# A graph layer's ending and loading: fewer, longer transfers, and the output written over x

**Trace summary.** How to read it: one execution, slowest core, us unless ns; L and a number is a source line. 1 busy time by engine, 2 the same in 40 slices (tenths; PEclk the granted TensorE clock), 3 DMA queues, 4 the chain that set the end, 5 groups by cost and what they waited for, 6 DMA issues and landing times.

```text
span 647.8 us, 6290 instructions
## 1 busy us (share of the span) xinstructions
PE 505.6 (78%) x2906; PEld 215.9 (33%) x2906; DVE 39.8 (6%) x48; ACT 37.8 (6%) x56; POOL 0.7 (0%) x6
## 2 busy tenths in 40 slices
PE   0286988786879788876978788797689787997796
PEld 0032333333334333332433333233234233322255
DVE  4910000000000000000000000000000000000000
ACT  0000010001001000100000010001001000100001
POOL 0000000000000000000000000000000000000000
PEclk9997989889889889989899989798989798999999
DMA  9999999999999999999999999999999999999995
GB/s 356 437 435 434 435 420 419 437 435 443 438 431 429 419 434 437 440 437 428 425 428 440 437 437 431 425 425 440 441 434 437 416 431 427 426 430 424 432 420 226
DMA packets 11962, 274.90 MB, mean 424 GB/s; under 512 B 1584, under 2 KB 2992, under 8 KB 4784
## 3 DMA queue, kind: packets, MB, share of 16 engines
q1 hardware_dynamic: 10224, 272.63, 97.9%
q10 hardware_dynamic: 1728, 2.10, 0.9%
HBM read 272.63 MB, written 2.10 MB: 424 GB/s over the span
## 4 chain that ended last, share of the span: by engine, by line
DMA 72%; PE 27%; SPq 1%; issue 0%; ACT 0%; DVE 0%
DMA adj_ring<-adj_tiles 61%; PE acc L177 25%; DMA adj_ring<-adj_wide 5%; DMA adj_ring<-adj_single 5%; PE acc L199 1%; SPq L128 0%; SPq L129 0%; PE z L185 0%; PE z L191 0%; PE z L207 0%; SPq L136 0%; SPq L131 0%; ACT sq L282 0%; ACT std L285 0%; DVE y L318 0%
## 5 line engine op out<-in xcount | busy, mean ns | idle before, releaser
L177 PE MATMUL acc<-adj_ring,xd 128*64 128x384 f32 (+1 forms) x2560 | 473.1, 530 | 135.8 <-DMA adj_ring<-adj_tiles 126.8
L177 PEld LDWEIGHTS acc<-adj_ring,xd 128*64 128x64 f32 x2560 | 189.8, 146 | 413.0 <-issue 249.7
L306 DVE TENSOR_REDUCE sq_sum<-sq 128x6 f32<-128x384 f32 (+1 forms) x10 | 5.7, 566 | 574.0 <-ACT sq L268 574.0
L266 ACT COPY aggT<-acc 128x384 f32<-128x384 f32 (+1 forms) x10 | 4.9, 490 | 420.0 <-PE acc L177 420.0
L266 ACT ACT_TABLE_LOAD x9 | 11.5, 1283 | 161.1 <-DMA out<-y 160.0
L199 PE MATMUL acc<-adj_ring,xd 128*64 128x128 f32 x248 | 15.0, 276 | 1.9 <-DMA adj_ring<-adj_single 1.9
L199 PEld LDWEIGHTS acc<-adj_ring,xd 128*64 128x64 f32 x248 | 13.3, 137 | 4.0 <-DMA adj_ring<-adj_single 3.6
L271 ACT ACT_TABLE_LOAD x9 | 11.5, 1283 | 0.2
L185 PE MATMUL z<-xc,ident 128*128 (+1 forms) x20 | 9.3, 549 | 1.2 <-DMA adj_ring<-adj_wide 1.2
L191 PEld LDWEIGHTS z<-ident,aggT 128*128 128x128 f32 x62 | 7.7, 191 | 3.3 <-ACT aggT L266 3.2
L191 PE MATMUL z<-ident,aggT 128*128 128x128 f32 x62 | 8.7, 277 | 0.0
(11 more groups left out here) (20 smaller groups left out, 8.9 us busy)
## 6 DMA issues: line engine op xcount, KB each, us to landing
adj_ring<-adj_tiles SPq DMA_DIRECT2D x36, 6144.0 KB, 32.3
adj_ring<-adj_wide SPq DMA_DIRECT2D x16, 2048.0 KB, 31.8
adj_ring<-adj_single SPq DMA_DIRECT2D x2, 1536.0 KB, 38.5
xd<-u SPq DMA_DIRECT2D x4, 512.0 KB, 7.2
xc<-x SPq DMA_DIRECT2D x4, 512.0 KB, 7.9
out<-y ACTq DMA_DIRECT2D x9, 192.0 KB, 18.5
adj_ring<-adj_single SPq DMA_DIRECT2D x1, 1152.0 KB, 34.8
adj_ring<-adj_single SPq DMA_DIRECT2D x1, 1024.0 KB, 36.8
```

The lines of the kernel that those rows point to most:

```text
L177: last = nc.tensor.matmul(acc[h * D:(h + 1) * D, 0:width], xd[:, first + b, :], adj_ring[:, col:col + width], start=(first + b == 0), stop ...
L266: nc.scalar.copy(aggT[:, 0:width], acc[:, 0:width]).then_inc(acc_copied, 1)
L306: nc.vector.tensor_reduce(sq_sum[:, 0:cb], sq[:, 0:cb], AX.X, ALU.add).then_inc(sq_summed, 1)
```

**Timings so far.**

| what | value |
|---|---|
| time of the profiled execution | 649.56 us |
| span in its profile | 647.8 us |
| busy: TensorE, weight loads, VectorE, ScalarE | 505.6, 215.9, 39.8, 37.8 us |
| chain that ended last: DMA, TensorE | 72%, 27% of the span |
| moved by DMA | 274.90 MB, 424 GB/s over the span |
| looped loads (36, 6144 KB each), issue to landing | 32.3 us |
| wide loads (16, 2048 KB each), issue to landing | 31.8 us |
| stores of looped sections (9, 192 KB each), issue to landing | 18.5 us |
| mask and product on VectorE, four parts each | 2.8 and 4.9 us |
| last quarter's mask starts, centered xd is ready | 14.52 us, 25.4 us |

**Computes.**

```python
# x: 8192 x 64, adj: 8192 x 8192, u: 8192 x 64, all float32
keep = (u >= 0.1).astype(x.dtype)
x_drop = x * keep / 0.9
x = _layernorm(x + jnp.matmul(adj, x_drop), axis=-1)   # over the 64 features, eps 1e-5
```

**Change tried.** u and x come in one load each (16 KB a partition) and are masked and multiplied whole. The looped sections' output is written over the rows of x that they have used up, and one store takes all nine sections, after the last of them; the wide section's output goes there too. The wide section is loaded in 8 loads of 12, 12, 12, 8, 8, 4, 4 and 4 column blocks (4 KB a partition each) instead of 16 of 4, and the ring's places for all last loads are laid out one behind the other. In the last single section only the final load of 2 blocks is multiplied directly into z1 (before, the last two loads were), and the folded aggregate is added behind it.

```diff
-WIDE_TB = 4
-WIDE_TILES = ROWS // WIDE_TB
+WIDE_LOADS = [12, 12, 12, 8, 8, 4, 4, 4]
...
-DIRECT = [0, 2]
+DIRECT = [0, 1]
...
+def last_places():
+    widths = [b * 2 * WIDE for b in WIDE_LOADS] + [b * P for loads in SINGLE_LOADS for b in loads]
+    taken = [(s * SLOT, (s + 1) * SLOT, MAIN - SLOTS + s + 1) for s in range(SLOTS)]
+    places = []
+    at = 0
+    for n, width in enumerate(widths):
+        if at + width > SLOTS * SLOT:
+            at = 0
+        used = max(count for first, end, count in taken if first < at + width and at < end)
+        places.append((at, width, used))
+        taken.append((at, at + width, MAIN + n + 1))
+        at += width
+    return places
...
-            for i in range(XPARTS):
-                part = slice(i * XB * D, (i + 1) * XB * D)
-                sp.dma_start(xd_flat[:, part], u_rows[:, part]).then_inc(x_loaded[i], 16)
-                sp.dma_start(xc_flat[:, part], x_rows[:, part]).then_inc(x_loaded[i], 16)
+            sp.dma_start(xd_flat[:, :], u_rows[:, :]).then_inc(u_loaded, 16)
+            sp.dma_start(xc_flat[:, :], x_rows[:, :]).then_inc(x_loaded, 16)
...
+            for n, (at, width, used) in enumerate(LAST):
+                sp.wait_ge(tile_used, used)
+                sp.dma_start(adj_ring[:, at:at + width],
+                             adj_last[first:first + P * width].rearrange("(p c) -> p c", p=P)
+                             ).then_inc(last_loaded[n], 16)
+                first += P * width
...
-            for k, blocks in enumerate(SINGLE_LOADS[1][moved:]):
-                if k == DIRECT[1] - 1:
-                    fold_back(pe, 1)
-                pe.wait_ge(last_loaded[n % PLACES], (n // PLACES + 1) * 16)
-                last = multiply_direct(pe, 1, n % PLACES * PLACE, blocks, first)
-                first += blocks
-                n += 1
-            last.then_inc(z1_ready, 1)
+            pe.wait_ge(last_loaded[n], 16)
+            multiply_direct(pe, 1, LAST[n][0], SINGLE_LOADS[1][-1], first)
+            fold_back(pe, 1).then_inc(z1_ready, 1)
...
-            act.wait_ge(z_begin, section + 2)
-            act.dma_start(out_rows[:, bass.ds(row0 * D, cb * D)],
-                          y[:, 0:cb].rearrange("p b d -> p (b d)")).then_inc(out_stored, 16)
...
             with act.Fori(0, LOOPED) as g:
-                act_section(act, g, (g + 1) * TILES, g * CB, HALF)
-                act.wait_ge(out_stored, (g + 1) * 16)
-            act_section(act, LOOPED, MAIN + WIDE_TILES, WIDE_ROW0, WIDE)
+                act_section(act, g, (g + 1) * TILES, HALF)
+            act.wait_ge(z_begin, LOOPED + 1)
+            act.dma_start(out_rows[:, 0:WIDE_ROW0 * D], xc_flat[:, 0:WIDE_ROW0 * D]).then_inc(out_stored, 16)
+            act_section(act, LOOPED, MAIN + len(WIDE_LOADS), WIDE)
+            act.wait_ge(z_begin, LOOPED + 2)
+            act.dma_start(out_rows[:, WIDE_ROW0 * D:SINGLE_ROW[0] * D],
+                          xc_flat[:, WIDE_ROW0 * D:SINGLE_ROW[0] * D]).then_inc(wide_stored, 16)
...
-            nc.vector.tensor_tensor(y[:, 0:cb], z[:, 0:cb * D].rearrange("p (b d) -> p b d", d=D),
+            nc.vector.tensor_tensor(xc_flat[:, bass.ds(row0 * D, cb * D)].rearrange("p (b d) -> p b d", d=D),
+                                    z[:, 0:cb * D].rearrange("p (b d) -> p b d", d=D),
                                     rstd[:, 0:cb].unsqueeze(2).to_broadcast([P, cb, D]),
                                     ALU.mult).then_inc(z_begin, 1)
...
-            for i in range(XPARTS):
-                part = slice(i * XB * D, (i + 1) * XB * D)
-                dve.wait_ge(x_loaded[i], 32)
-                nc.vector.tensor_scalar(xd_flat[:, part], xd_flat[:, part], P_DROP, 1.0 / (1.0 - P_DROP),
-                                        ALU.is_ge, ALU.mult).then_inc(mask_ready, 1)
-                dve.wait_ge(mask_ready, i + 1)
-                nc.vector.tensor_tensor(xd_flat[:, part], xc_flat[:, part], xd_flat[:, part],
-                                        ALU.mult).then_inc(dropped, 1)
+            dve.wait_ge(u_loaded, 16)
+            nc.vector.tensor_scalar(xd_flat[:, :], xd_flat[:, :], P_DROP, 1.0 / (1.0 - P_DROP),
+                                    ALU.is_ge, ALU.mult).then_inc(mask_ready, 1)
+            dve.wait_ge(mask_ready, 1)
+            dve.wait_ge(x_loaded, 16)
+            nc.vector.tensor_tensor(xd_flat[:, :], xc_flat[:, :], xd_flat[:, :], ALU.mult).then_inc(dropped, 1)
```

More of the change, by code:

```diff
@@ L27, with build @@
 WIDE_ROW0 = LOOPED * CB
-WIDE_TB = 4
-WIDE_TILES = ROWS // WIDE_TB
-PLACE = WIDE_TB * 2 * WIDE
-PLACES = SLOTS * SLOT // PLACE
-CUT = SLOT // PLACE
+WIDE_LOADS = [12, 12, 12, 8, 8, 4, 4, 4]
 SINGLE_ROW = [WIDE_ROW0 + WIDE_CB, WIDE_ROW0 + WIDE_CB + 1]
 SINGLE_LOADS = [[24, 24, 16], [18, 14, 10, 8, 6, 4, 2, 2]]
-DIRECT = [0, 2]
-LOADS = [MAIN + WIDE_TILES, MAIN + WIDE_TILES + len(SINGLE_LOADS[0])]
-XPARTS = 4
-XB = ROWS // XPARTS
+DIRECT = [0, 1]
+LOADS = [MAIN + len(WIDE_LOADS), MAIN + len(WIDE_LOADS) + len(SINGLE_LOADS[0])]
 P_DROP = 0.1
 EPS = 1e-5
-def build(nc, x, adj_tiles, adj_wide, adj_single, u, out):
+def last_places():
[11 more added lines that the diff above has]
+    return places
+LAST = last_places()
+def build(nc, x, adj_tiles, adj_last, u, out):
     f32 = mybir.dt.float32
@@ L80, in build @@
         rstd = sb("rstd", [P, WIDE_CB])
-        y = sb("y", [P, WIDE_CB, D])
         aggT1 = [sb(f"aggT1_{i}", [P, P]) for i in range(2)]
@@ L91, in build @@
         z1 = [bank(f"z1_{i}") for i in range(2)]
-        x_loaded = [sem(f"x_loaded{i}") for i in range(XPARTS)]
+        u_loaded = sem("u_loaded")
+        x_loaded = sem("x_loaded")
         adj_loaded = [sem(f"adj_loaded{i}") for i in range(SLOTS)]
-        last_loaded = [sem(f"last_loaded{i}") for i in range(PLACES)]
+        last_loaded = [sem(f"last_loaded{i}") for i in range(len(LAST))]
         tile_used = sem("tile_used")
@@ L119, in build @@
         out_stored = sem("out_stored")
+        wide_stored = sem("wide_stored")
         last_stored = sem("last_stored")
@@ L137, in _ @@
                                  adj_tiles[r * SLOTS + s]).then_inc(adj_loaded[s], 16)
[L139 to L151, removed]
-                n += 1
-            first = 0
[L154 to L163, removed]
+            first = 0
+            for n, (at, width, used) in enumerate(LAST):
[4 more added lines that the diff above has]
+                first += P * width
         @block.gpsimd
@@ L206, in multiply_direct @@
             for b in range(blocks):
-                last = nc.tensor.matmul(z1[i][:, 0:D], adj_ring[:, at + b * P:at + (b + 1) * P], xd[:, first + b, :],
-                                        start=False, stop=(first + b == ROWS - 1))
-            return last
+                nc.tensor.matmul(z1[i][:, 0:D], adj_ring[:, at + b * P:at + (b + 1) * P], xd[:, first + b, :],
+                                 start=False, stop=False)
         def fold_back(pe, i):
             pe.wait_ge(acc1_copied, i + 1)
-            return nc.tensor.matmul(z1[i][:, 0:D], aggT1[i][:, :], fold[:, :], start=False, stop=(DIRECT[i] == 0))
+            return nc.tensor.matmul(z1[i][:, 0:D], aggT1[i][:, :], fold[:, :], start=False, stop=True)
         @block.tensor
@@ L230, in _ @@
             n = 0
-            for t in range(WIDE_TILES):
-                pe.wait_ge(last_loaded[n % PLACES], (n // PLACES + 1) * 16)
-                if t == WIDE_TILES - 2:
+            first = 0
+            for blocks in WIDE_LOADS:
+                pe.wait_ge(last_loaded[n], 16)
+                if n == len(WIDE_LOADS) - 2:
                     start_z(pe, LOOPED, WIDE_ROW0, WIDE)
@@ L236, in _ @@
                         nc.tensor.matmul(z1[i][:, 0:D], ident[:, :], xc[:, SINGLE_ROW[i], :], start=True, stop=False)
-                multiply(pe, n % PLACES * PLACE, WIDE_TB, t * WIDE_TB, WIDE)
+                multiply(pe, LAST[n][0], blocks, first, WIDE)
+                first += blocks
                 n += 1
@@ L243, in _ @@
                 for k, blocks in enumerate(SINGLE_LOADS[i][:moved]):
-                    pe.wait_ge(last_loaded[n % PLACES], (n // PLACES + 1) * 16)
-                    multiply_single(pe, i, n % PLACES * PLACE, blocks, first, end)
+                    pe.wait_ge(last_loaded[n], 16)
+                    multiply_single(pe, i, LAST[n][0], blocks, first, end)
                     first += blocks
@@ L253, in _, with act_section @@
                             fold_back(pe, 0).then_inc(z1_ready, 1)
-            for k, blocks in enumerate(SINGLE_LOADS[1][moved:]):
-                if k == DIRECT[1] - 1:
-                    fold_back(pe, 1)
-                pe.wait_ge(last_loaded[n % PLACES], (n // PLACES + 1) * 16)
-                last = multiply_direct(pe, 1, n % PLACES * PLACE, blocks, first)
-                first += blocks
-                n += 1
-            last.then_inc(z1_ready, 1)
-        def act_section(act, section, loads, row0, width):
+            pe.wait_ge(last_loaded[n], 16)
```

(40 more changed lines are left out.)

**Effect.** New time over old: 0.9972, so close to no change.

The changed kernel takes 647.56 us, the median of 8 runs (647.30 to 647.95), against 649.36 us (649.19 to 649.77, 8 runs) for the kernel before: 1.80 us less, a ratio of 0.9972 with a 95% interval of 0.9963 to 0.9981. Three of the eight runs of before (649.59, 649.68 and 649.77) match those whose median is the 649.68 us given at the start; the other five alone have a median of 649.25 us, by which the gain would be 1.69 us. The profiled executions are 647.95 and 649.56 us, their spans 646.2 and 647.8 us.

The account below looks back on a forecast made before the run. The prediction took DMA traffic to bound the kernel, so the same bytes must pass sooner or the ends shorten. Its terms, 1.0 + 0.7 + 0.6 + 0.2 = 2.5 us less, gave 647.2 us, range 645.3 to 650.0.

Parts of the forecast that it names:

- u and x in one load each: Front: eight loads of u and x in rows of 4 KB lose 1.6 us; rows of 16 KB give back 1.0.
- one store for nine: Stores: 5.8 us for 2.10 MB against 4.8 at 434 GB/s; nine stores made one save about 0.7 us.
- wide section in longer rows: Wide section: 33.5 MB pass at 428 GB/s in rows of 16 KB; rows of 48 and 32 KB save 0.6 us.
- order of the last product and the fold: End, TensorE's chain from 638.2 us: the copy hides behind the last direct product, 0.2 us less.
- the DMA traffic bounds the kernel: Whole kernel: from 12 us the 16 engines are always busy; TensorE, busy 78% of the span, waits for loads.
- the product of masked x may begin later at no cost: Front: mask and product end some 3 us later, TensorE starts as much later; three ring slots keep loads from waiting.
- The rival, 652.5 us: Whole kernel: 4 KB rows already at full rate, large store disturbs wide loads, 3 us later start comes through; slower 0.13.

**Why the prediction was right, and which term of it was not.**

The main cause of the measured 1.80 us: loads from HBM bound the kernel from its first microseconds to its last loads, and after the change the same bytes pass sooner in two stretches. One is the front: with the eight loads of u and x put back alone the kernel took 648.81 us, 1.04 us more than the changed kernel. The other is the wide section: loaded in sixteen loads again, it made the kernel take 648.32 us, 0.55 more. With the last two loads multiplied directly again the kernel took 647.90 us, 0.18 more. The three make 1.77 of the 1.80 us. The 95% intervals reach some 0.6 us to either side of each, so the split rests on the single runs and the traces. The single runs of the first two (648.65 to 648.86, 648.22 to 648.51) lie clear of the changed kernel's (647.30 to 647.95); those of the third overlap with them, and its 0.18 us rests on the chain of waits, where 0.20 us come back.

In the wide section the reason is the length of the rows, the contiguous piece that a load moves for one partition: the queue carries 433 GB/s in rows of 48 KB and 428 in rows of 16 KB. At the front it is in part the rows, about 411 GB/s with rows of 4 KB against 424 with 16 KB, and in part that there are two loads for eight.

| term of the sum | forecast, us | measured by undoing it, us |
|---|---|---|
| u and x in one load each | 1.0 | 1.04 |
| one store for nine | 0.7 | -0.13 |
| wide section in longer rows | 0.6 | 0.55 |
| order of the last product and the fold | 0.2 | 0.18 |
| sum | 2.5 | 1.64 (the whole change: 1.80) |

- The forecast was 2.5 us less, 647.2 us; it was 1.80 less, 647.56 us. The 0.7 us between them are the size of the term for the stores, below.
- That the DMA traffic bounds the kernel, and that the product of masked x may begin later at no cost, held. The forecast had VectorE's whole-array mask and product end 3 us later, and TensorE start as much later. In the trace centered xd is ready at 26.8 us where it was at 25.4, 1.4 later: the mask of 2.29 us, from 8.56 us on, runs before x has landed at 13.51. TensorE waits for the first tile anyway, which lands at 27.98 us (before at 29.07), so it starts earlier and not later.
- The front's 1.0 us came out, in part by luck. The loss there was put on eight loads in rows of 4 KB, and the gain on longer rows. With one load each in rows of 4 KB the kernel took 648.31 us, so by the medians the rows make about half, 0.54 us, and the number of loads the other half, 0.50. The traces agree: from 6 to 7 us the DMA engines moved 221 and 246 GB/s in the two kernels with eight loads and 410 in the two with one each. Why, no run shows.
- The step that failed is the term of the stores: it took the 5.8 us that the stores' packets were busy for their cost, 1.0 us over what their 2.10 MB need at 434 GB/s, and credited the change with 0.7 of it. With nine stores put back the kernel took 647.64 us, no more than with one. In the tiles' landings each store of 0.197 MB pushed the queue back by 0.46 us, hardly more than its bytes' 0.45 at 433 GB/s. The packets' busy time did fall, from 5.8 to 5.2 us, but the kernel's time did not. So the busy time of a queue's packets was no measure of what it costs the other queue; why the longer time of short store rows holds up no loads, no run shows. The landings of before, 0.46 against 0.45 us a store, would have given this term as 0.1 us.
- The wide section's 0.6 us came out, for the reason given, longer rows: in eight loads but with rows of 16 KB the kernel took 648.34 us, as with sixteen loads.
- The 0.2 us at the end came out, for the reason given: with the fold behind the last direct product, TensorE has 1.07 us left from the same product on, where it had 1.27.
- The rival, 652.5 us, did not occur. It had rows of 4 KB pass at full rate, but they passed at about 411 GB/s; it had the later start come through, but TensorE started earlier; and it had the one large store disturb the wide loads. That it did, by 4.06 us in two steps and with TensorE idle for 5.40 us, but this is its own bytes' time, which the nine stores had taken earlier.

**What to carry to other kernels.**

Where one queue bounds a kernel, measure its rate from when equal tiles land, not from the busy time of packets, and compare it at each row length: what differs there is what longer rows can give back, also for a few megabytes at the front, where fewer loads gave back as much again. Fewer and larger stores beside a full load queue gained nothing here, because their bytes already passed at the queue's rate; what looked like a collision only moved time from one place to another. At the end, put the step that waits for another engine behind the last product that doesn't.

**What the runs showed of the hardware that was not expected.**

Rows of 1.5 KB written beside the loads cost the queue hardly more than their bytes (0.46 us for 0.197 MB, where 433 GB/s make 0.45), while loads in rows of 4 KB lost 5% (411 GB/s against 433) and in rows of 16 KB 1% (428). The Trainium skill, DMA: Bandwidth & Descriptors, section "Why small descriptors are slow (HBM only)", tells of a fixed overhead for each packet; the loads here agree in kind, and the stores beside them do not.

In every kernel one step between two tiles is longer than the others: the third tile lands 15.75 us after the second before the change and 16.00 after it, where steps without a store take 14.53. Over all eight kernels the step takes 15.42 to 16.00 us, and no later step makes up for the lost 0.9 to 1.5. The DMA view for that stretch, 42.6 to 58.5 us, has one packet of instructions in it, of 0.02 MB, on a queue of its own. But such a packet doesn't lengthen every step that it falls in. The span has ten of them:

```profile
q8 instruction: 10, 0.16, 0.1%
```

In the changed kernel the next two fall between 75 and 80 and between 105 and 110 us, in steps that take 14.53 and 14.54 us. No run took a packet away, so the cause stays open.
